# A decoder layer on eight cores: the first load split in two, and warm-up products on built-in constants

## What was changed

x is packed by tile. The first load holds the query and key weights and tile 0 of x (192 KB of the 256); tile 1 of x comes in a new load, `rest`, issued right behind it into the columns next to tile 0, and TensorE waits for it before the second query and key product. The warm-up products take both operands from a built-in bf16 constant of 1.0, one column repeated by a stride of zero; the tile `warm`, its memset and TensorE's wait for it are gone. There are 15 warm-up products in place of 16.

```diff
-WARM_UPS = 16
+WARM_UPS = 15
 PACKS = dict(
-    first=(("xT", T), ("w_qk", 2 * D)),
+    first=(("w_qk", 2 * D), ("x0T", P)),
+    rest=(("x1T", P),),
...
+            if pack == "rest":
+                loaded = part["first"][:, 2 * D + P:2 * D + T]
+            else:
+                loaded = sb(pack + "_pack", [P, columns + (P if pack == "first" else 0)])
...
-        xT, w_qk, w_v, w_g = part["xT"], part["w_qk"], part["w_v"], part["w_g"]
+        xT, w_qk, w_v, w_g = part["first"][:, 2 * D:2 * D + T], part["w_qk"], part["w_v"], part["w_g"]
...
-        warm = sb("warm", [P, P], BF16)
+        warm = nc.const_aps.tensor(1.0, [P, 1], BF16)
...
-            sp.dma_start(part["first"][:, :], a["first"]).then_inc(s["first_loaded"], 16)
+            sp.dma_start(part["first"][:, 0:2 * D + P], a["first"]).then_inc(s["first_loaded"], 16)
+            sp.dma_start(part["rest"], a["rest"]).then_inc(s["rest_loaded"], 16)
             sp.dma_start(part["second"][:, :], a["second"]).then_inc(s["second_loaded"], 16)
...
-            dve.memset(warm[:, :], 0.0).then_inc(s["warm_made"], 1)
...
-                    mm(bank[:, to, 0:T], warm[:, :], warm[:, :].unsqueeze(1).broadcast_to([P, T // P, P]))
-
-            pe.wait_ge(s["warm_made"], 1)
+                    mm(bank[:, to, 0:T], warm.broadcast_to([P, P]), warm.broadcast_to([P, T]))
+
             keep_warm(WARM_BANK, WARM_UPS)
             pe.wait_ge(s["eps_made"], 1)
             pe.wait_ge(s["first_loaded"], 16)
             for j in range(J):
+                if j:
+                    pe.wait_ge(s["rest_loaded"], 16)
                 mm(bank[:, QK_BANK[j], 0:2 * D], xT[:, tokens(j)], w_qk).then_inc(s["qk_proj"], 1)
```

More of the change, by code:

```diff
@@ L49 @@
 """.split()
-LOADS = "first_loaded small_loaded second_loaded mid_loaded late_loaded ffn_loaded bias_hi_loaded bias_lo_loaded".split()
+LOADS = "first_loaded rest_loaded small_loaded second_loaded mid_loaded late_loaded ffn_loaded bias_hi_loaded bias_lo_loaded".split()
 ONCE = """
-warm_made ones_made ident_made apart_made decays_made decays_causal centre_made wide_ident_made consts_made norm_w_scaled v_zeros bias_zeros ones_bd_zeros
+ones_made ident_made apart_made decays_made decays_causal centre_made wide_ident_made consts_made norm_w_scaled v_zeros bias_zeros ones_bd_zeros
 ones_bd_made max_zeros max_rows_made eps_made norm_eps_made head_eps_made block_zeros block_made
@@ L81, in post_ln_decoder @@
         for pack, members in PACKS.items():
-            loaded = sb(pack + "_pack", [P, sum(n for _, n in members)])
+            columns = sum(n for _, n in members)
+            if pack == "rest":
+                loaded = part["first"][:, 2 * D + P:2 * D + T]
+            else:
+                loaded = sb(pack + "_pack", [P, columns + (P if pack == "first" else 0)])
             part[pack] = loaded
@@ L988, in of_core @@
     def of_core(c):
-        arrays = dict(shared, xT=x[c].T, ctxT=np.concatenate([context[c], context[c]]).T)
+        arrays = dict(shared, x0T=x[c, 0:P].T, x1T=x[c, P:].T, ctxT=np.concatenate([context[c], context[c]]).T)
         packs = {pack: np.concatenate([arrays[n].reshape(P, -1) for n, _ in members], axis=1) for pack, members in PACKS.items()}
```

## The program it belongs to

```python
x = layernorm(x + retention(x))          # 4 heads, rotary q and k, decay mask, gated
x = layernorm(x + cross_attention(x, context))   # 16 heads of 8
x = layernorm(x + moe(x))                # 8 experts 128x128, the top two, silu, combine

# how retention begins
q = (x @ Wq.T).reshape(B, T, H, dk)
k = (x @ Wk.T).reshape(B, T, H, dk)
q, k = _apply_rotary(q, k)
v = jnp.transpose((x @ Wv.T).reshape(B, T, H, dv), (0, 2, 1, 3))
g = (x @ Wg.T).reshape(B, T, H, dv)
```

## The kernel as it stood

| | before |
|---|---|
| median of 3 runs | 41.04 us (40.96 to 41.37) |
| the profiled execution's own time | 41.07 us |
| its span, slowest core (core 5) | 39.3 us |
| spans of the eight cores | 37.8 to 39.3 us |
| TensorE busy | 33.3 us, 85% |
| VectorE busy | 25.4 us, 65% |
| ScalarE busy | 20.8 us, 53% |
| chain that ended last | TensorE 77%, VectorE 5%, GpSimd 4%, ScalarE 3% |
| DMA | 1.83 MB, 1443 packets |

### Its profile

How to read it: one execution, slowest core, us unless ns; L and a number is a source line. 1 busy time by engine, 2 the same in 40 slices (tenths; PEclk the granted TensorE clock), 3 DMA queues, 4 the chain that set the end, 5 groups by cost and what they waited for, 6 DMA issues and landing times.

```text
span 39.3 us, 876 instructions; the slowest of 8 cores (37.8 to 39.3 us)
## 1 busy us (share of the span) xinstructions
PE 33.3 (85%) x302; PEld 26.6 (68%) x302; DVE 25.4 (65%) x92; ACT 20.8 (53%) x50; POOL 13.4 (34%) x27
## 2 busy tenths in 40 slices
PE   0999999999999999999999989994999999970000
PEld 0667788858877779999778967942897599750000
DVE  1894738826797969469962065667589899435800
ACT  0799940355991663947509374942358995230000
POOL 2840600000009940063999400064000697005500
PEclk9999999999999999999999999999999999999975
DMA  0169959952000000000000000000000000000031
GB/s 0 32 193 394 131 136 272 271 190 68 1 0 0 17 0 0 0 0 0 0 8 0 0 0 17 0 0 0 0 0 0 0 0 0 0 0 0 0 106 28
DMA packets 1443, 1.83 MB, mean 47 GB/s; under 512 B 416, under 2 KB 928, under 8 KB 1440
## 3 DMA queue, kind: packets, MB, share of 16 engines
q1 hardware_dynamic: 1296, 1.72, 16.8%
q10 hardware_dynamic: 144, 0.07, 0.9%
HBM read 1.65 MB, written 0.13 MB: 45 GB/s over the span
## 4 chain that ended last, share of the span: by engine, by line
PE 77%; DVE 5%; POOL 4%; ACT 3%; issue 2%; POOLq 1%; DVEq 0%
PE bank L650 74%; POOL ln_rate L270 4%; ACT probsT L387 3%; DVE ln_stats L560 2%; PE bank L674 1%; POOLq L73 1%; DVE x L574 1%; DVE y L574 1%; PE bank L880 1%; DVE ln_mv L569 1%; ACT mixT_sb L419 1%; DVE warm L437 0%; DVE ln_tick L568 0%; DVEq L567 0%
## 5 line engine op out<-in xcount | busy, mean ns | idle before, releaser
L650 PE MATMUL bank<-warm 128*128 128x256 bf16 x16 | 3.6, 419 | 1.0 <-DVE warm L437 1.0
L278 POOL TENSOR_TENSOR key_bd<-key,small_pack 128x1024 fp32r<-128x1024 f32 x1 | 1.9, 1904 | 7.2 <-ACT key L345 7.2
L270 POOL TENSOR_TENSOR ln_rate<-ln_mv,minus_half 128x1 f32<-128x1 f32 x4 | 2.1, 549 | 6.4 <-DVE ln_mv L569 6.4
L650 PE MATMUL bank<-ffn_r,x_r 128*128 128x512 f32 (+1 forms) x18 | 3.7, 353 | 0.0
L650 PEld LDWEIGHTS bank<-warm 128*128 128x128 bf16 x16 | 2.3, 147 | 1.9 <-DVE warm L437 1.0
L650 PEld LDWEIGHTS bank<-ffn_r,x_r 128*128 128x128 f32 x18 | 2.9, 189 | 0.5
L387 ACT ACTIVATE probsT<-bank 128x1024 f32<-128x1024 f32 x2 | 2.0, 1024 | 1.9 <-PE bank L650 1.9
L407 ACT ACTIVATE h_sb<-bank 128x512 f32<-128x512 f32 x4 | 2.4, 594 | 1.0 <-PE bank L650 0.9
L305 POOL TENSOR_TENSOR diag<-ident,w_all 128x128 f32<-128x128 f32 x4 | 1.5, 411 | 3.9 <-DVE w_all L614 3.9
L531 DVE TENSOR_REDUCE neg_max<-bank 128x8 f32<-128x512 f32 x4 | 2.6, 686 | 0.4 <-PE bank L650 0.4
L293 POOL TENSOR_TENSOR ffn_r<-ffn_pack,ffn_r 128x1032 fp32r<-128x1032 f32 x1 | 2.4, 2367 | 0.0
(11 more groups left out here) (143 smaller groups left out, 86.9 us busy)
## 6 DMA issues: line engine op xcount, KB each, us to landing
ffn_pack<-ffn_dram SPq DMA_DIRECT2D x1, 580.0 KB, 8.0
mid_pack<-mid_dram SPq DMA_DIRECT2D x1, 320.0 KB, 5.4
first_pack<-first_dram SPq DMA_DIRECT2D x1, 256.0 KB, 3.1
second_pack<-second_dram SPq DMA_DIRECT2D x1, 256.0 KB, 3.3
late_pack<-late_dram SPq DMA_DIRECT2D x1, 128.0 KB, 5.3
out_dram<-y SPq DMA_DIRECT2D x2, 64.0 KB, 1.6
small_pack<-small_dram ACTq DMA_DIRECT2D x1, 68.5 KB, 3.3
bias_r<-bias_hi SPq DMA_DIRECT2D x1, 4.0 KB, 6.1
```

Source lines behind the costliest of these rows:

```text
L270: pool.tensor_tensor(rate, var_eps, minus_half[:, 0:var_eps.shape[-1]], ALU.pow).then_inc(done, 1)
L278: pool.tensor_tensor(key_bd[:, :, :], key[:, :].unsqueeze(1).broadcast_to([D, XH, XK]), head_mask.unsqueeze(2).broadcast_to([D, XH, XK]), ...
L650: return pe.matmul(o, l, r, start=start, stop=stop, **k)
```

## On the chip

Slower: a run takes 5.4% more time than it did.

| | before | after |
|---|---|---|
| median | 41.09 us (4 runs) | 43.49 us (4 runs, 43.18 to 46.49) |
| ratio to before, 95% interval | | 1.054 (1.049 to 1.059) |
| profiled execution | 41.07 us | 43.24 us |
| its slowest core | core 5, 39.3 us | core 6, 41.4 us |
| the other seven cores | 37.8 to 39.2 us | 38.7 to 39.9 us |

The change costs 5.4%. A ratio counts only the executions within about 1.5% of a kernel's quickest, so single times are listed where that matters, and executions with two or more cores at a mean granted clock of 0.87 or less are left out as disturbances: the kernel before has such ones too, and the one of 46.49 us has all eight cores there.

A forecast was written before the change was run, and what follows sets the result against it. TensorE was taken as the busy engine from the start, opening the chain that ended last. Of a first product 0.3 to 0.35 us earlier, 0.2 us was to reach the end: 41.04 - 0.2 = 40.84 us, range 40.5 to 41.3.

The forecast's parts named there:

- The earlier first product: TensorE's start: warm-up ends near 3.85 us, first load lands near 3.8, first real product starts 0.3 to 0.35 us earlier.
- What of it reaches the end: Slowest core, core 5: with the clock rising at the same moment, 0.33 us earlier start saves only 0.2 us.
- the second pack's landing: SyncE's queue: one more issue, 0.38 us, moves it from 4.5 to near 4.9 us, still before TensorE needs it.
- The slower path: First load lands late, TensorE idles some 0.3 us, clock rises later: 1.2 us lost, 42.0 us; slower by over 1%: 0.13.

## Afterwards

### Why the prediction was wrong

**What it said.** TensorE would start its first real product 0.3 to 0.35 us sooner, part of this would reach the end, and the kernel would take 40.84 us, 41.3 at most. It took 43.49 us, a ratio of 1.054 (1.049 to 1.059).

**The main cause.** The new load of x's second tile makes the second pack (value and gate weights) land about 2 us later, at 6.75 us in place of about 4.8 us in the median of the eight cores. TensorE, which had 16 or 15 warm-up products to bridge the first load and nothing to bridge the second, idles for it: 1.30 us on the slowest core. On that core TensorE then works at 1.2 GHz, its lower clock, until about 10 us, and the slowest core sets the time. A neighbour in the same execution waited 1.32 us for a pack that came at the same moment, went on at 2.4 GHz and finished 1.5 us sooner (39.9 us against 41.4). In each of the kernel's three executions of 43.2 to 43.7 us one or two cores took 41.3 to 41.9 us, while the others took 38.7 to 40.2. With the first load split and the old warm-up put back the kernel took 41.51 to 43.53 us; with the warm-up part alone (operands from a constant, 15 products) the ratio was 0.9965 (0.992 to 1.001). The changed kernel with six useless products ahead of the wait for the second pack took 41.7 us. So of the about 2.1 us between 43.2 and 41.1, 1.5 are TensorE's clock and about 0.6 the wait for the data itself.

**The earlier first product: right, but under-sized.** The forecast was 0.3 to 0.35 us; the weight load came 0.41 us sooner on the slowest core. The warm-up began 0.21 us earlier (0.83 against 1.04) in place of 0.17, and the product that was dropped was worth 0.24 us (3.60 less 3.36) in place of 0.2. The smaller first load, landing 2.6 to 3.3 us after its issue in place of 3.1 to 3.5, let six of eight cores start then; with the shorter warm-up and the whole first load only two did.

**What of it reaches the end: not shown.** I expected 0.2 us saved with the moment of the clock's rise unchanged. The warm-up part alone, without the smaller first load, saved 0.35% of 41.1 us, 0.14 us, with an interval that includes no saving at all.

**The step that failed: the second pack's landing.** I added one issue, 0.38 us, to the 4.5 us at which it landed on core 5 and got 4.9 us, before it is needed, so the sum holds no wait for it. Measured: 5.9 to 7.2 us on the eight cores, and a wait on every one of them, 0.4 to 1.5 us. Two faults are in this step. I took one core's landing for all: in the same trace of before, cores 0, 2 and 7 had it 4.5 to 5.0 us after the issue in place of 3.3 on core 5, and two of them already waited for it. And I treated a landing as issue plus a constant. It is not: a small unused load of 8 KB in the same slot shifted the median landing by 0.8 us for a later issue of 0.47, the split shifted it by 2. The rate at which the loads come in shows where the time goes. Between 3.3 and 3.9 us, in the midst of the second pack, it was 394 GB/s before the change and 119 after it, in the median of the eight cores. Before the change each core had its lull only after 3.9 us, on the slowest core when both packs were nearly through (30 GB/s for 0.6 us).

**Where in the queue the tile's load stands: no remedy.** Issued from ScalarE, with the second pack issued as early as before, the kernel took 42.4 to 43.7 us; on six of eight cores both loads came late. The Trainium skill, "DMA: Bandwidth & Descriptors", section "Issuing engines are not separate DMA queues", says that all issuing engines end on the same 16 DMA engines and that a second issuer only saves issue time. That run agrees: the second pack still took 4.7 to 5.2 us on six cores, and the 64 KB took 5.8 us on the slowest.

**The slower path: the right mechanism at the wrong load.** I named an idle TensorE whose clock rises later, but at the first load, priced at 1.2 us or 42.0 us in all, and gave slower 0.13. Later is what happened on the slowest core of the profiled execution, for 1.5 us. With the split alone a core lost a clock that had already risen, which I did not name. The path at the first load exists too: with the warm-up part alone, a core that waited 0.59 us for the first pack ran at 1.2 GHz until 9.4 us and took 40.6 us. But in the changed kernel the wait is at the second load, where every core has one. The Trainium skill, "TensorE: Matmul & The Clock Gate", section "HAM oscillation — how this bites in real kernels", describes waits for data that bring TensorE back to its lower clock. This case agrees that they can: with the split alone, a core whose four products had taken 1.03 us took 1.91 us for four after 1.94 us of waiting, at a granted clock of 0.5.

**What stays open.** Why the load rate breaks after the first 256 KB, and what the later lull is. The break was there in each of the four kernels with the tile's 64 KB issued between the first and the second pack on SyncE's queue (51 to 119 GB/s in the median between 3.3 and 3.9 us), and not with the warm-up part alone (360) or with 8 KB in that place (365 and 333). With nothing queued behind the second pack the break was still there, and the pack landed 4.15 us after its issue in the median in place of 5.05; so, by one execution of each, the loads behind it carry 0.9 us of the delay and not all. Spreading the same 8 KB over 128 rows in place of 16 moved the median landing only from 3.85 to 4.1 us after the issue. Another size of the new load, or longer rows than its 512 bytes, was not tried. Nor is it shown why one core loses the clock and another does not: five cores of the changed kernel idled for 1.0 to 1.5 us, and four of them went on at 2.4 GHz. What the shorter warm-up adds to the split's loss is open as well: one core or two were slow in all three executions with both, and in two of four with the split alone.

### What to carry to other kernels

Before one more load is put ahead of others in a queue, look at when each later load lands on every core, not on one, and whom it feeds; here the smaller first load and the shorter warm-up bought a 0.4 us earlier start, and the extra load made a pack 2 us late. At the start of a kernel, where TensorE's clock has only just risen or has yet to rise, idle time can cost more than its length (here 1.5 us on top of a wait of 1.3): bridge each early wait for data with products that nobody reads, not only the first. On eight cores the time is that of the unluckiest. Four of the 24 cores in the three executions here were slow; as an estimate, if cores fare independently, a chance of one in six each spoils three executions in four (1 - (5/6)^8 = 0.77).

### What the runs showed of the hardware

- TensorE's clock can fall, or rise late, after little idle time: at 2.4 GHz before and 1.2 GHz after 1.94 us of it, and at 1.2 GHz until 9.4 us after 0.59 us. Idle times of 1.0 to 1.5 us left four other cores at 2.4 GHz. With six bf16 products in the gap, 0.8 to 1.4 us of work, all eight cores of the profile were at 2.4 GHz behind it, and no core ran over 40.1 us in any of four executions.
- The granted clock in a profile showed the fall (0.5 in three slices of 1.04 us in a row) but not a clock that had yet to rise: it read 1.00 where four products took 1.91 us in place of 1.03. There the durations of equal products tell the level.
- Between 3.3 and 3.9 us the loads came in at 394 GB/s per core in the median, and at 51 to 119 in each of four kernels in which 64 KB of 512-byte rows stood between the two first big loads on the queue.
- 64 KB issued on a second queue beside a 256 KB load took 3.6 to 5.8 us to land, and 2.5 to 3.2 us in the changed kernel, where they went ahead of it on the same queue.
- An issue took SyncE 0.41 to 0.42 us for 8 KB in 16 rows as for 256 KB in 128.
- A 320 KB load landed 2.8 to 3.9 us after its issue with no other load ahead of it in flight, and 5.3 to 6.1 us when it was issued behind 512 KB.
